# Local attention layers: per-engine queue places for every step, and head norms by logarithm and exponential

## The diff under test

Every kind of step gets a place of its own on each engine, in units of one tile; each engine's queue is the sorted list of its steps. The order of the instructions on an engine may so differ from that on the others; the waits name the step that is needed, and ScalarE copies the transposes in the order in which TensorE makes them. The root, the bound and the reciprocal of the head norms become a maximum with 1e-24, a logarithm and an exponential with scale -0.5, and ScalarE's table set that holds both is asked for at the start of each layer.

```diff
+        squares = s.sb("squares", [P, 2, LHEADS, 2])
...
-        def prepare_tensor(t):
-
-            return {-4: ([("k", t)], []), -1: ([("q", t)], []), 2: ([("v", t)], []), 3: ([("x", t)], []), 6: ([], ["k", "q"])}
-
-        def preparing(step):
-
-
-            t = step // NP + 1
-            return [(u, step - NP * (u - 1)) for u in (t, t + 1) if 0 <= u < NTOK and step - NP * (u - 1) >= -4]
-
-
-        pr_at, tr_at = {}, {}
-        for step in range(-NP - 4, STEPS + 8):
-            if step % 2 and 0 <= step - 3 < STEPS:
-                for kind in "pe":
-                    tr_at[kind, (step - 3) // 2] = len(tr_at)
-            for t, p in preparing(step):
-                products, transposes = prepare_tensor(t).get(p, ([], []))
-                for item in products:
-                    pr_at[item] = len(pr_at)
-                for kind in transposes:
-                    for b in range(2):
-                        tr_at[kind, t, b] = len(tr_at)
+        UNIT_STEPS = ("S", "W", "Tp", "Te", "exp", "Cp", "Ce", "att", "max", "shift", "total", "share", "weigh")
+        pe_turns = {"k": -1.465, "q": -1.017, "v": -0.647, "x": -0.578, "Tk0": -0.477, "Tk1": -0.471, "Tq0":
+                    -0.334, "Tq1": -0.258, "S": -0.059, "Tp": 0.591, "Te": 0.669, "W": 0.863}
+        act_turns = {"square_k": -1.317, "copy_k": -1.175, "square_q": -1.014, "copy_q": -0.974, "root": -0.728,
+                     "copy_v": -0.647, "copy_x": -0.582, "Cq0": -0.398, "Cq1": -0.33, "Ck1": -0.294, "Ck0":
+                     -0.055, "exp": 0.103, "Cp": 0.478, "Ce": 0.85, "att": 0.958}
+        dve_turns = {"sum_k": -1.157, "cos_k": -1.112, "sum_q": -0.856, "cos_q": -0.766, "bound": -0.752,
+                     "norm_k": -0.504, "norm_q": -0.254, "max": 0.097, "shift": 0.129, "total": 0.262, "share":
+                     0.318}
+        pool_turns = {"sin_k": -1.377, "add_k": -1.375, "sin_q": -1.063, "add_q": -0.813, "weigh": 0.069}
+
+        def queue(turns):
+
+            steps = [(n / UN + at if kind in UNIT_STEPS else n + at, kind, n) for kind, at in turns.items()
+                     for n in range(UNITS if kind in UNIT_STEPS else NTOK)]
+            return [(kind, n) for _, kind, n in sorted(steps)]
+
+        pe_queue, dve_queue, pool_queue = queue(pe_turns), queue(dve_turns), queue(pool_turns)
+        pr_at = {step: at for at, step in enumerate(step for step in pe_queue if step[0] in ("k", "q", "v", "x"))}
+        tr_at = {step: at for at, step in enumerate(step for step in pe_queue if step[0][0] == "T")}
+        copies = iter(("C" + kind[1:], n) for kind, n in tr_at)
+        act_queue = [next(copies) if step[0][0] == "C" else step for step in queue(act_turns)]
         assert len(pr_at) == PR and len(tr_at) == TR * NTOK
         kind_at = lambda w, t: 2 * t + 1 - w
-
-        def attention(units, prepare):
-
-            for step in range(-NP - 4, STEPS + 8):
-                if step >= -1:
-                    units(step)
-                for t, p in preparing(step):
-                    prepare(t, p)
+        both = lambda a, b: max(tr_at[a], tr_at[b])
...
+                def product(kind, t):
+
+                    if kind in "qv":
+                        n = i * (2 * NTOK) + (kind_at("vq".index(kind), t) + 1)
+                        pe.wait_ge(S["sq_done"], n)
+                        pe.wait_ge(S["copy_done"], n)
+                        pe.wait_ge(S["cos_done"], n)
+                    elif t:
+                        pe.wait_ge(S["v_done"], i * (2 * NTOK) + 2 * t)
+                    lhs = xs[:, t * P:(t + 1) * P] if kind == "v" else xs[:, WIN + t * P:WIN + (t + 1) * P]
+                    off = {"q": 0, "k": LINNER, "v": 2 * LINNER}[kind]
+                    for h in range(2):
+                        last = pe.matmul(pr[:, h * BANK:(h + 1) * BANK], lhs,
+                                         w_qkv[:, off + h * BANK:off + (h + 1) * BANK], start=True, stop=True)
+                    last.then_inc(S["pr_ps"], 1)
...
+                def scores(x):
+
+                    t, u = divmod(x, UN)
+                    if u == 0:
+                        pe.wait_ge(S["tr_free"], i * (TR * NTOK) + (both(("Tk1", t), ("Tq1", t)) + 1))
+                    if x:
+                        pe.wait_ge(S["sub_done"], i * UNITS + x)
+                    for odd in range(2):
...
+                def weights_turned(kind, x):
+
+                    n = tr_at[kind, x]
+                    pe.wait_ge(S["p_done"], i * UNITS + (x + 1))
+                    if n >= 2:
                         pe.wait_ge(S["tr_free"], i * (TR * NTOK) + (n - 1))
+                    if kind == "Tp":
...
+                for kind, n in pe_queue:
+                    if kind == "S":
+                        scores(n)
+                    elif kind == "W":
+                        values(n)
+                    elif kind in ("Tp", "Te"):
+                        weights_turned(kind, n)
+                    elif kind[0] == "T":
+                        rotated("qk".index(kind[1]), n, int(kind[2]))
+                    elif kind == "x":
+                        early_values(n)
+                    else:
+                        product(kind, n)
                 pe.wait_ge(loaded["w_o"], i * 16 + 16)
...
+                act.preload_act_table_set("natural_log_exp_and_others")
...
-                    if p == 2:
-                        act.wait_ge(S["ss_done"], i * (2 * NTOK) + (2 * t + 2))
-                        act.activation(ss[:], ss[:], ACT.Sqrt).then_inc(S["root_done"], 1)
...
+                def root(t):
+
+                    act.wait_ge(S["bound_done"], i * NTOK + (t + 1))
+                    act.activation(ss[:], ss[:], ACT.Ln).then_inc(S["log_done"], 1)
+                    act.wait_ge(S["log_done"], i * NTOK + (t + 1))
+                    act.activation(ss[:], ss[:], ACT.Exp, scale=-0.5).then_inc(S["norm_done"], 1)
+
...
+                def rotate(kind, w, t):
+
+                    n = i * (2 * NTOK) + (kind_at(w, t) + 1)
+                    if kind == "add":
+                        pool.wait_ge(S["sin_done"], n)
+                        pool.wait_ge(S["cos_done"], n)
+                        pool.tensor_tensor(cosd[:, w, :], cosd[:, w, :], sind[:, w, :], ALU.add)\
+                            .then_inc(S["add_done"], 1)
                         return
...
+            dve.memset(squares[:, :, :, 1:2], 1e-24)
...
-                    if p == 3:
-                        dve.wait_ge(S["root_done"], i * NTOK + (t + 1))
-                        dve.tensor_scalar(ss[:], ss[:], 1e-12, None, ALU.max).then_inc(S["bound_done"], 1)
-                        dve.wait_ge(S["bound_done"], i * NTOK + (t + 1))
-                        dve.reciprocal(ss[:], ss[:]).then_inc(S["norm_done"], 1)
-                        dve.wait_ge(S["norm_done"], i * NTOK + (t + 1))
...
+                def sum_squares(w, t):
+                    dve.wait_ge(S["sq_done"], i * (2 * NTOK) + (kind_at(w, t) + 1))
+                    dve.tensor_reduce(squares[:, w, :, 0], heads(sind[:, w, :]), AX.X, ALU.add).then_inc(S["ss_done"], 1)
+
+                def normalise(w, t):
+                    dve.wait_ge(S["add_done"], i * (2 * NTOK) + (kind_at(w, t) + 1))
+                    dve.wait_ge(S["norm_done"], i * NTOK + (t + 1))
+                    dve.tensor_tensor(heads(cosd[:, w, :]), heads(cosd[:, w, :]),
+                                      ss[:, w, :].unsqueeze(2).to_broadcast([P, LHEADS, LDIM]), ALU.mult)\
+                       .then_inc(S["rot_done"], 1)
+
...
+                    elif kind == "bound":
+                        dve.wait_ge(S["ss_done"], i * (2 * NTOK) + (2 * n + 2))
+                        if n:
+                            dve.wait_ge(S["rot_done"], i * (2 * NTOK) + 2 * n)
+                        dve.tensor_reduce(ss[:], squares[:], AX.X, ALU.max).then_inc(S["bound_done"], 1)
+                    else:
+                        what, of = kind.split("_")
+                        {"cos": times_cos, "sum": sum_squares, "norm": normalise}[what]("qk".index(of), n)
```

More of the change, by code:

```diff
@@ L1412, in local_stage @@
         UNITS = UN * NTOK
-        STEPS = 2 * UNITS
         TR = 4 + 2 * UN
@@ L1484, in _ @@
                 pe.wait_ge(S["xs_done"], i * 2 + 1)
[L1486 to L1530, removed]
-                        for odd in range(2):
[L1532 to L1544, removed]
@@ new lines, in rotated @@
+                def rotated(w, t, b):
+                    x = tr_at["T" + "qk"[w] + "01"[b], t]
+                    pe.wait_ge(S["rot_done"], i * (2 * NTOK) + (kind_at(w, t) + 1))
+                    if x >= 2:
+                        pe.wait_ge(S["tr_free"], i * (TR * NTOK) + (x - 1))
+                    for c in range(4):
+                        pair = 4 * b + c
+                        last = pe.transpose(tr[:, x % 2, c * P:(c + 1) * P],
+                                            cosd[:, w, pair * P:(pair + 1) * P], g.ident[:])
```

(144 more changed lines are left out.)

115 lines of the change are left out of this document (39 added, 76 removed).

## What the kernel has to compute

```python
def l2norm(t):
    return t / jnp.maximum(jnp.linalg.norm(t, axis=-1, keepdims=True), 1e-12)
...
def attn_layer(x, Wqkv, qs, ksc, Wo):          # 16 heads of 64, six layers
    q, k, v = jnp.split(x @ Wqkv, 3, -1)       # to heads
    q = l2norm(q) * qs
    k = l2norm(k) * ksc
    q = q * cos * scale + rotate_half(q) * sin * scale
    k = k * cos / scale + rotate_half(k) * sin / scale
    out = local_attention(q, k, v)             # window of 32: softmax over the own and the previous window
    return out @ Wo
```

## Where the time went without the edit

| | before |
|---|---|
| time, median of 3 (lowest to highest) | 5286.41 us (5279.97 to 5289.52) |
| the profiled execution's own time | 5288.22 us |
| its span in the trace | 5285.9 us |
| TensorE busy (granted clock 0.895 on average) | 4481.0 us, 85% |
| VectorE busy | 2851.6 us, 54% |
| ScalarE busy | 2555.4 us, 48% |
| GpSimd busy | 2778.6 us, 53% |
| local stage in the span | 600 to 2385 us |

### Its profile

The page is one execution under the profiler, slowest core; times in us unless marked ns, Lnnn a source line. Parts: engine busy times, 40 slices in busy tenths (PEclk is TensorE's granted clock), DMA queues, the critical chain, the costliest instruction groups (busy, mean ns, idle before and its releaser), DMA issues. The chain is left out here.

```text
span 5285.9 us, 68491 instructions
## 1 busy us (share of the span) xinstructions
PE 4481.0 (85%) x21823; PEld 2209.1 (42%) x21823; DVE 2851.6 (54%) x3426; ACT 2555.4 (48%) x4400; POOL 2778.6 (53%) x1598
## 2 busy tenths in 40 slices
PE   6988676776767777776987999999999999999983
PEld 2333243443434343442334454544444454545431
DVE  3665464645646374643566555555555555555505
ACT  1444463645546363641553555555555555555540
POOL 0000252534535262630002889788888888888990
PEclk6777798988989898996787999999999999999995
DMA  0000000000000000000001000000000000000000
GB/s 17 3 2 0 33 1 22 1 17 6 13 10 13 10 1 21 1 1 11 1 1 30 2 1 4 2 3 3 3 3 3 3 2 3 1 4 1 1 0 9
DMA packets 18027, 34.97 MB, mean 7 GB/s; under 512 B 3418, under 2 KB 12250, under 8 KB 16746
## 3 DMA queue, kind: packets, MB, share of 16 engines
q1 hardware_dynamic: 17642, 30.22, 1.8%
HBM read 29.69 MB, written 0.52 MB: 6 GB/s over the span
## 5 line engine op out<-in xcount | busy, mean ns | idle before, releaser
L1190 POOL TENSOR_TENSOR xat_p_sum<-xat_p_sum,xat_p_full 128x1024 f32<-128x1024 f32 x768 | 1836.2, 2391 | 227.3 <-ACT xat_p_full L1140 190.4
L1231 DVE TENSOR_REDUCE xat_part<-xat_ring 128x2 f32<-128x1024 f32 (+1 forms) x815 | 933.9, 1181 | 550.3 <-PE xat_ring L1009 547.5
L1140 ACT ACTIVATE xat_p_full<-xat_sc 128x512 f32<-128x512 f32 (+1 forms) x1632 | 870.8, 594 | 727.5 <-PE xat_sc L1049 691.3
L1048 PE MATMUL xat_sc<-xat_q_hh,xat_k_hl 128*128 128x512 f32 (+1 forms) x1632 | 779.5, 478 | 15.4 <-ACT xat_p_full L1140 14.0
L1035 PE MATMUL xat_acc<-xat_p_full,xat_v 128*64 128x512 f32 (+1 forms) x3264 | 792.0, 605 | 0.0
L1049 PE MATMUL xat_sc<-xat_q_lm,xat_k_h 128*128 128x512 f32 (+1 forms) x1632 | 646.5, 396 | 0.0
L1728 POOL TENSOR_TENSOR loc_weights_n<-loc_probs,loc_rinv 128x512 f32<-128x512 f32 (+1 forms) x384 | 303.5, 811 | 465.8 <-DVE loc_rinv L1824 312.7
L1712 POOL TENSOR_TENSOR loc_sind<-loc_qk,loc_tab 128x512 f32<-128x512 f32 x192 | 238.9, 1266 | 449.2 <-DVE loc_ss L1768 449.2
L1507 PE MATMUL loc_pr<-loc_w_qkv,loc_xs 128*128 128x512 f32 x576 | 369.3, 776 | 100.7 <-DVE loc_cosd L1775 55.3
L1048 PEld LDWEIGHTS xat_sc<-xat_q_hh,xat_k_hl 128*128 128x128 f32 (+1 forms) x1632 | 304.3, 186 | 303.0 <-issue 156.7
L1035 PEld LDWEIGHTS xat_acc<-xat_p_full,xat_v 128*64 128x64 f32 (+1 forms) x3264 | 197.1, 136 | 368.5 <-issue 289.9
(11 more groups left out here) (409 smaller groups left out, 7202.5 us busy)
## 6 DMA issues: line engine op xcount, KB each, us to landing
loc_w_qkv<-in_L_ffn_w SPq DMA_DIRECT2D x6, 1536.0 KB, 7.2
loc_w_o<-in_L_ffn_wo SPq DMA_DIRECT2D x6, 512.0 KB, 3.3
xat_ctxT<-in_ctxT SPq DMA_DIRECT2D x12, 256.0 KB, 2.7
xat_w_qk<-in_L_xattn_wqk SPq DMA_DIRECT2D x16, 128.0 KB, 2.0
loc_w<-in_L_ffn_w SPq DMA_DIRECT2D x6, 341.0 KB, 3.0
loc_w<-in_L_ffn_w SPq DMA_DIRECT2D x6, 192.0 KB, 2.4
loc_rope<-in_rope SPq DMA_DIRECT2D x1, 1024.0 KB
xat_w_o<-in_L_xattn_wo SPq DMA_DIRECT2D x16, 64.0 KB, 1.8
```

The source lines that it names most:

```text
L1048: pe.matmul(to, k_hl[:, lo:lo + size], q_hh[:, e, cols(h)], start=True, stop=False)
L1140: act.activation(p_full[0:size, at_.buffer(t), cols(h)], sc[0:size, n % 3, :], ACT.Exp, scale=GROUP ** -0.5).then_inc(S["exp_done"], 1)
L1190: pool.tensor_tensor(p_sum[:, e, :], first_in, p_full[:, at_.buffer(t), :], ALU.add)\
L1231: ins = dve.tensor_reduce(part[:, 2 * t:2 * t + 2, c], slot[:, :, 0:chunks[c][1]], AX.X, ALU.max)
```

## Timing with the edit

Faster: a run takes 5.6% less time than it did.

| | before | after |
|---|---|---|
| median | 5287.34 us (5279.97 to 5289.52) | 4970.90 us (4969.59 to 5030.51) |
| profiled execution, its span | 5288.22, 5285.9 us | 4972.20, 4969.2 us |
| ratio | | 0.9435, 95% interval 0.9398 to 0.9472 |

The kernel is 316 us faster, and the predicted range (4990 to 5230 us) lies above it. One of the four executions after took 5030.5 us, at a mean granted clock of 0.866 where the others had 0.907, and the ratio of the fast runs (0.9435) lies above that of the two medians (0.940).

The account below looks back on a forecast made before the run. The prediction took queue order and waits between queues as the limit, with TensorE's busy time as nearest floor. Its terms, 120 + 55 = 175 us saved, gave 5110 us, range 4990 to 5230.

Parts of the forecast that it names:

- VectorE stands on the softmax loop, so about 1.8 us per tile leave it: Local layers' attention: bound, reciprocal and root wait leave VectorE's path, about 1.8 us of the 2.5 us per tile.
- The step that counted 0.7 us a tile of the table loads on the path: Head norms on ScalarE: of 2.3 us saved, 0.7 us counts, the reload standing directly ahead of an exponential.
- The norms' term of 120 us: Head norms of the six local layers: 2.5 us saved in each of 48 tiles, 120 us.
- the term of 55 us: Local attention: norm, rotation and transpose work fills VectorE's 304 us of waits, a little under a fifth recovered, 55 us.
- The floor: First layer's attention part: TensorE's busy time, 193 of 255 us, as nearest floor, leaving room for 29 us per layer and more.
- each layer's serial start stays: Start of each local layer: its serial part remains as before, with no gain counted there.
- The rival told in the prediction, a misplaced step that makes the engines wait: In-order queues: 0.8 us lost in each of 192 units, norms' gain off the path, 5440 us; chance of slower 0.08.
- the 1.16 us that the prediction took off VectorE as the bound's own: Head norms on VectorE: the 1.16 us bound falls away in each tile, within the 1.8 us.

## Afterwards

### Why the prediction was wrong

The direction was right; the time was not: 5110 us with a range of 4990 to 5230 us was forecast, and 4970.9 us was measured. The gain was 316 us, not 175.

**Main cause.** The new order of the steps, on all four engines together, closed the gaps of TensorE, which sets the pace of the attention part. Before, a steady tile (a later one of a layer's eight) took 27.2 us: 21.3 us of TensorE work and 5.9 us of waits for ScalarE's copies (the values' copy 1.94 us, the copy-out of a unit twice 1.11, the keys' 0.96, the queries' 0.76). After, a tile of 19.57 us has 0.40 us of waits. The new places with the old norms took 5065 us against 5289 us, 223 us less (ratio 0.9585, 0.9548 to 0.9622), with 20.93 us a steady tile. The new norms with the old places took 5278 us, 11 us less (ratio 0.9978, 0.9963 to 0.9994). The two together took 4971 us.

**The clock's share.** Of the 7.6 us a tile, 5.5 us are waits and 2.1 us are TensorE's busy time at equal work. Before, a part of the work ran at the lower level of 1.2 GHz: after the idle 1.94 us the key product took 3.52 us, at a granted clock of 0.54 in that stretch, against 1.88 us for the query product of the same size; the granted clock of the tile was 0.94, and 1.00 after. By the Trainium skill, page "TensorE: Matmul & The Clock Gate", section "What's actually happening", the throttled state is the default and activity releases it; the trace agrees as far as it goes, with the lower level only behind the longest wait of the tile before, and never in the tile after. The new places with the old norms kept 1.00 with waits of 1.37 and 0.33 us. No run held the clock up with the waits in place, so that these 2.1 us are read from the traces and not isolated.

**The step "VectorE stands on the softmax loop, so about 1.8 us per tile leave it" failed.** With the old order VectorE lost this work and wait, and a late tile still took 27.1 to 27.2 us. In the traces the chain of a tile ran between TensorE and ScalarE: TensorE's transposes ended, ScalarE's copies began, TensorE waited for them. No VectorE step ended one of the five waits. VectorE's own waits (0.8 us for an exponential, 2.17 us for a transpose) were not what TensorE waited for.

**The step that counted 0.7 us a tile of the table loads on the path failed too.** With the loads alone taken out of the kernel before, one execution took 5289 us against 5289 us: ScalarE waited 1.56 us for TensorE's transposes where a load had been. With them taken out of the new order, the steady tile stayed at 20.94 us; that execution was 38 us shorter (5027 against 5065 us), outside the steady tiles, and what the loads are worth there is not settled by one execution. The Trainium skill, page "ScalarE: Activation LUTs", section "Table sets: the hidden batching unit", says that one set holds both the exponential and the logarithm; the trace agrees, with no load left inside a tile. But 123 us of loads saved on ScalarE paid nothing for the steady tile.

**The norms' term of 120 us came near in size by luck.** Once the order is new, the new norms are worth 94 us (5065 to 4971 us; 1.36 us in a steady tile, more in the first two tiles of a layer), for another reason than the one given. There the old bound and reciprocal stand right ahead of the keys' normalisation, and TensorE waits 1.37 us for it. The worth of one part depends on the other: 11 us alone, 94 us behind the reorder.

**The large miss was the term of 55 us, a little under a fifth of VectorE's 304 us of waits.** It was sized from the waits of the wrong engine, and discounted by a guess. The order alone gave 223 us, four times as much. The floor was misread as well: TensorE's 193 us of a 255 us layer contained work at the half clock, and fell to 179 us with the gaps gone. The statement that each layer's serial start stays held: 16.5 and 15.8 us to the first bound.

**The rival told in the prediction, a misplaced step that makes the engines wait, is real, though the change doesn't have it.** The kernel before with nothing but TensorE's values moved a half step later took 5461 us (ratio 1.032). The kernel after with the normalisations a few instructions later on VectorE took 5073 us in one execution, 2.37 us more a tile. New places on TensorE and ScalarE alone (5298 us, one execution) or on VectorE and GpSimd alone (5411 us, one execution) bring no gain at all: the places are a set. Which of the single places within the set carry most stays open.

### What to carry to other kernels

Follow the waits round one steady period. Busy and idle time add up to the period on every engine, so the sum alone names nothing; the engines to look at are those whose steps end each other's waits all the way round, here TensorE's transposes and ScalarE's copies. Their waits, not those of the engine that looks to be in the dependency chain, are what a reorder can win. With in-order queues, test an order as a whole; one step moved alone lost 3%, and half of the queues moved gained nothing. Work taken off a queue pays only once that engine's step ends a wait in that chain, so price it after the reorder (here 94 us), not before it (11 us).

### What the runs showed of the hardware

Two instructions, one on VectorE and one on GpSimd, stretched when they overlapped, and the one that began later paid. With the new places and the old norms GpSimd's addition began first and VectorE's normalisation (1.2 us elsewhere) took 2.87 us, to 1.08 us behind the addition's end at 709.23:

```profile
706.87 2.36 POOL L1722 TENSOR_TENSOR loc_cosd<-loc_cosd,loc_sind 128x1024 f32<-128x1024 f32 x1
...
707.44 2.87 DVE L1797 TENSOR_TENSOR loc_cosd<-loc_cosd,loc_ss 128x1024 f32<-128x1024 f32 x1
```

In the kernel after the normalisation began at 734.54, ahead of the addition, took 1.37 us, and the addition took 3.35 us:

```profile
734.54 1.37 DVE L1800 TENSOR_TENSOR loc_cosd<-loc_cosd,loc_ss 128x1024 f32<-128x1024 f32 x1
...
734.78 3.35 POOL L1726 TENSOR_TENSOR loc_cosd<-loc_cosd,loc_sind 128x1024 f32<-128x1024 f32 x1
```

The Trainium skill, page "GPSIMD Engine Reference", section "Specifications", says that GpSimd's way to SBUF is shared with VectorE, with contention for VectorE instructions that have two SBUF inputs, as this one has; the two traces agree. It is the likely reason why 0.8 us of bound and reciprocal cost 1.36 us a tile: at 1.37 us the normalisation would have ended at 708.81 us, before TensorE was done with its scores at 709.06 us. No run isolates it.

The old norm's bound stretched too. In the kernel before it took 1.16 us, and its row has a wait for the square root just ahead. It is not that wait that stretched it: with the table loads taken out of the kernel before, the root ended 0.87 us ahead of the bound, and the bound took 1.75 us. It ended 0.04 us behind the end of GpSimd's addition (805.35 us):

```profile
803.00 2.35 POOL L1717 TENSOR_TENSOR loc_cosd<-loc_cosd,loc_sind 128x1024 f32<-128x1024 f32 x1
...
803.64 1.75 DVE L1796 TENSOR_SCALAR loc_ss<-loc_ss 128x32 f32<-128x32 f32 x1
```

In the traces of the kernel before and of this run every bound behind the first of a layer overlapped that addition and ended 0.04 us behind it. In the new places with the old norms the bound of a steady tile took 0.44 us. So a part of the 1.16 us that the prediction took off VectorE as the bound's own was time in which GpSimd's addition ran.
